# Softmax sums of layer 0 in rows by 128-token chunk, with a stored output bias, in a two-layer attention, int8 and expert kernel

## The chip, the cores and the metric

One core of one Trainium2 chip runs the whole program. The metric is the device time of one execution in microseconds (us), as the median over several. The engines are named as in the profile: PE (TensorE), DVE (VectorE), ACT (ScalarE), POOL (GpSimd), and SP, which here only issues transfers.

## What is computed

4096 tokens of 512 numbers go through four residual steps: a local cross-attention (16 heads; a token attends to the four context rows that end at its segment), an int8 linear layer, a full cross-attention over 128 context rows, and a top-1 mixture of eight experts with 256 slots each.

```python
x = x + L0_xattn(layernorm(x), ctx, seg)          # out = softmax(q k / sqrt(32)) v @ Wo.T
x = x + L0_ffn(layernorm(x), rhs)                 # int8: round(lhs / lhs_scale) @ q_rhs, scaled back
x = x + L1_xattn(layernorm(x), ctx, ctx)          # with biases; out = ctx @ out_w.T + out_b
x = x + L1_ffn(layernorm(x))                      # experts

def L1_ffn(x):
    probs = softmax(x @ w_switch + b_switch)
    routes = probs.argmax(-1)
    ...
    h = relu(einsum('ecd,edh->ech', buf_e, w1) + b1[:, None, :])
    y = einsum('ech,ehd->ecd', h, w2) + b2[:, None, :]
    out = where(keep[:, None], y_flat[slot], x)
    return out * scale[:, None]
```

## The kernel before

Each layer's 4096 tokens are cut into eight superblocks of 512 tokens (four chunks j of 128); superblocks s = 0 to 7 are layer 0, 8 to 15 layer 1 (LAST = 15). A loop over i from -2 to 14 is a software pipeline, written out for each engine: in stage i the engines work on five superblocks at once. X = i+2 gets its layer norm and transposes, F = i+1 its q projection and the row maxima, i itself the scores, exponentials and weighted sums, O = i-1 the division by the softmax sums, the output projection and the residual, and TT = i-2 its tail: the int8 layer in layer 0, the routing in layer 1. Behind the loop the last superblocks drain, and then eight experts of four units each run, bound by PE. Every engine executes its own list in the order written; semaphores connect them. Products of full precision are made of three matmuls (helper lines L302 to L304) of a high and a low part; the "low" helpers on DVE (q_low, c_low, wo_low) make the low parts.

The softmax sums. In `weighted(s, m)` (PE, four head groups m) each of the four heads g of a group adds the exponentials over the 128 keys with a stationary matrix `ones_sum[:, m, :]` of 128x32, in which columns 8m to 8m+7 are one (L1721). All four m accumulate in `sum_bank`, whose rows 32g + 8m to 8m+7 then all hold the sums of head (g, m) for 512 tokens: every sum stands there eight times. `inverse(s, h)` on DVE (L1174) takes the reciprocal of all 128 rows in two halves of 256 columns. `inverse_rows(s)` on SP stores every eighth row, 16 rows of 2 KB, to a scratch in DRAM and loads it back broadcast over the 32 rows of a head into `c_full`, which `c_scale` (L1187) multiplies with the unnormalised result `c_raw`. `c_low` (L1193) follows, then PE's `project_out`.

The bias of layer 1's output projection, `bo_sb`, lies in the front of `zrow`; it is loaded in stage 7. In layer 0 the tail ends with `add_residual(s, j)` on POOL (L608), which gives the new x; SP stores that to `x2_scratch`, and loads it back for layer 1 twice, as input (`xa`) and as residual (`xb`, by `bias_rows`). In layer 1 `bias_xb(s, j)` on POOL (L614) adds the bias to each 128x512 chunk of `xb` before `residual(s, j)` on DVE (L1209) adds it to the projection. In a stage POOL does: the second half of tail_root(TT) (reciprocal root of the variance, L529 and L532), the four bias_xb of O in layer 1, add_residual of TT in layer 0, x_root(X), two small copies, the set shapes of X for the segment mask (`sets`, L512 to L523, layer 0 only), and the first half of tail_root(O).

`x_shifts` (L1036) makes the shift of the layer norm that ACT's `x_norm` (L735) needs. `results(e)` ends an expert:

```python
dve.wait_ge(e_y, NU * (e + 1))
...
for r in range(RT):
    v.tensor_tensor(y_sb[:, r, :], y_bank[r][:, :], b2_sb[:, :], ALU.add).then_inc(e_yb, 1)
v.tensor_copy(tok_id[:, :], tok[:, :, D].bitcast(i32)).then_inc(e_id, 1)
for r in range(RT):
    ...
    v.scalar_tensor_tensor(y_sb[:, r, :], y_sb[:, r, :], tok[:, r, D + 1:D + 2], tok[:, r, 0:D],
                           ALU.mult, ALU.add).then_inc(e_yout, 1)
```

POOL's `scatter` (L672) then writes the two halves of 128 rows to their tokens.

Of the kernel before, what the change touches and what calls it, by code (L numbers as in the profile page):

```python
# [40 lines left out]
def build(nc, x, ctxT, segT, seg, wq0, wkv0, wo0, rhs, wqkv1, bq1, bk1, bv1, wo1, bo1,  # L41
# [14 lines left out]
    with ctx:  # L56
# [45 lines left out]
        ones_sum = sb("ones_sum", [KEYS, KC, HD], fp32)  # L102
        q_sets = sb("q_sets", [P, 2, SUP], bf16)
# [24 lines left out]
        zrow = sb("zrow", [P, ROW], fp32)  # L128
        amax, lscale, linv = sb("amax", [P, NSUB], fp32), sb("lscale", [P, NSUB], fp32), sb("linv", [P, NSUB], fp32)
# [20 lines left out]
        bo_sb = zrow[:, 0:D]  # L150
# [107 lines left out]
        o_done, res_done, xb_biased = sem("o_done"), sem("res_done"), sem("xb_biased")  # L258
# [4 lines left out]
        x2_store = [sem(f"x2_store{j}") for j in range(NSUB)]  # L263
        rt_done, rt_evac, r_log, r_log_evac, r_lt, r_lt_evac = (
# [13 lines left out]
        e_y, e_yb, e_yout, e_id, y_store = sem("e_y"), sem("e_yb"), sem("e_yout"), sem("e_id"), sem("y_store")  # L278
# [49 lines left out]
        def _(sp):  # L328
# [29 lines left out]
            load(bv_sb[:, :], bv1.to_broadcast([P, D]), ld_w["bv"])  # L358

# [35 lines left out]
            def inverse_rows(s):  # L395
                sp.wait_ge(inv_done, 2 * (s + 1))
                load(inv_dram[s % 2, :, :].rearrange("g (m n) -> (g m) n", m=KC), inv[0:P:8, :], inv_store)
                sp.wait_ge(inv_store, 16 * (s + 1))
                wait(sp, o_done, NSUB * s)
                if s == 0:  # L400
                    sp.wait_ge(rhs_T, 1)
                for g in range(HPC):
                    load(c_of(s)[0][head(g), :, :].rearrange("p m n -> p (m n)"),
                         inv_dram[s % 2, g:g + 1, :].to_broadcast([HD, KC * SUP]), invb_load)
# [10 lines left out]
            for i in range(-2, NS - 1):  # L415
# [31 lines left out]
                if real(TT):  # L447
                    bias_rows(O, NSUB - 1)
                    for j in range(NSUB):
# [48 lines left out]
        def _(pool):  # L498
# [71 lines left out]
            step(g_.memset(ones_sum[:, :, :], 0.0))  # L570
# [39 lines left out]
            def bias_xb(s, j):  # L610
                pool.wait_ge(xb_load[j], 16 * (s + 1))
                if s == NSUP and j == 0:
                    pool.wait_ge(ld_w["bo"], 16)
                g_.tensor_tensor(xb[:, j, :], xb[:, j, :], bo_sb, ALU.add).then_inc(xb_biased, 1)  # L614
# [11 lines left out]
            for i in range(-2, NS - 1):  # L626
# [57 lines left out]
        def _(act):  # L684
# [327 lines left out]
        def _(dve):  # L1012
# [1070 lines left out]
```

## Time and profile before

| | |
|---|---|
| runs | 1237.12, 1239.06, 1244.24 us; median 1239.06 |
| the profiled execution | 1237.12 us, its span 1235.4 us, mean granted PE clock 0.977 |
| busy: PE, PEld, DVE, ACT, POOL | 1146.3 us (93%), 847.8 (69%), 900.8 (73%), 676.0 (55%), 297.5 (24%) |
| layer-0 stages 2 to 8 | 48.0 to 49.0 us each |
| stage 9 (481 to 532.6 us) | 51.6 us |
| layer-1 stages 10 to 14 | 45.6 to 46.4 us each |
| last superblocks (762 to 850 us) | 88 us |
| experts (850 to 1235 us) | 385 us, PE busy 369.5 |

A busy PE is not PE at its peak, and PE's weight loads (PEld) overlap its matmuls. In the rows below, a time in brackets is how long the engine stood idle before the row, and what released it. Stage i is counted by the loop; its stretches are read from DVE's row maxima and reciprocals.

### The profile page before, as it was taken

The page shows a single profiled execution, that of the slowest core. Times are in us where ns is not written, and L with a number is a line of the kernel's source. Part 1 is how long each engine was busy: PE and PEld are TensorE (multiplying, and loading weights), DVE is VectorE, ACT ScalarE, POOL GpSimd, SP SyncE. Part 2 cuts the span into 40 slices and gives each one's busy share as a digit, 9 for nine tenths or more (in the row PEclk, how much of TensorE's full clock was granted, in tenths as well). Part 3 has the DMA queues.
Part 4 walks back from the last instruction along what each step waited for, and adds up shares of the span by engine and source line. Part 5 has one row for each costly group of instructions (what it writes and reads, how often), then busy time and mean ns, then how long its engine had stood idle before and what let it go on. Part 6 is the DMA issues. An engine that isn't in the chain of part 4 may idle for free.

```text
span 1235.4 us, 23428 instructions
## 1 busy us (share of the span) xinstructions
PE 1146.3 (93%) x8848; PEld 847.8 (69%) x8864; DVE 900.8 (73%) x1548; ACT 676.0 (55%) x1038; POOL 297.5 (24%) x315
## 2 busy tenths in 40 slices
PE   6889999999999999899999999884999999999996
PEld 5655656656656556566666666463999999999995
DVE  5667978887788788979989988585565665665662
ACT  3354566566575665655655654542565565565561
POOL 7330342423420211412232231242020110210210
PEclk9799999999999999999999999995999999999998
DMA  9113145243241531332352342457645945944810
GB/s 318 43 35 112 27 130 158 71 161 107 93 150 33 163 112 44 113 104 87 87 173 75 87 116 71 138 189 250 225 148 207 321 152 189 330 157 176 314 39 18
DMA packets 84637, 170.59 MB, mean 138 GB/s; under 512 B 9139, under 2 KB 9779, under 8 KB 82624
## 3 DMA queue, kind: packets, MB, share of 16 engines
q1 hardware_dynamic: 80704, 161.15, 40.0%
q0 software_dynamic: 3840, 8.18, 1.8%
q8 instruction: 60, 0.98, 0.3%
q14 instruction: 33, 0.27, 0.1%
HBM read 139.63 MB, written 34.14 MB: 141 GB/s over the span
## 4 chain that ended last, share of the span: by engine, by line
PE 57%; DVE 27%; issue 6%; ACT 4%; DMA 3%; POOL 1%; SPq 1%; DVEq 0%; POOLq 0%; ACTq 0%
PE bank L302 14%; PE bank L304 14%; PE bank L303 14%; DVE negm L1114 10%; PE bank L1689 3%; DVE inv L1174 2%; DMA c_full<-inv_scratch 2%; DVE cT_lo L1193 2%; PE bank L1769 2%; DVE xs L1209 1%; DVE amax L1233 1%; PE bank L1717 1%; PE bank L1585 1%; ACT probs L701 1%; DVE xT_lo L1154 1%
## 5 line engine op out<-in xcount | busy, mean ns | idle before, releaser
L701 ACT ACTIVATE probs<-bank 128x512 f32<-128x512 f32 x256 | 131.8, 602 | 73.3 <-PE bank L1696 73.3
L1114 DVE TENSOR_REDUCE negm<-bank 128x4 f32<-128x512 f32 x256 | 158.5, 682 | 11.3 <-PE bank L1652 10.1
L302 PE MATMUL bank<-tT_hi,w_hi 128*128 128x256 f32 x512 | 145.8, 285 | 1.5 <-DVE tT_lo L1509 1.5
L304 PE MATMUL bank<-tT_hi,w_lo 128*128 128x256 f32 x512 | 145.8, 285 | 0.0
L303 PE MATMUL bank<-tT_lo,w_hi 128*128 128x256 f32 x512 | 145.8, 285 | 0.0
L1503 DVE TENSOR_TENSOR w_lo<-w_raw,w_hi 128x2048 fp32r<-128x2048 f32 x32 | 73.3, 2290 | 71.5 <-ACT w_hi L964 71.5
L672 POOL DMA_INDIRECT out<-y_sb,tok_id x16 | 41.5, 2592 | 340.4 <-DVE y_sb L1535 338.0
L302 PE MATMUL bank<-xT_hi,wq_hi 128*128 128x512 f32 x256 | 108.7, 425 | 6.5 <-DVE xn L1243 3.4
L964 ACT ACTIVATE w_hi<-w_raw 128x2048 fp32r<-128x2048 f32 x32 | 61.2, 1913 | 84.2 <-PE bank L304 84.2
L302 PEld LDWEIGHTS bank<-tT_hi,w_hi 128*128 128x128 f32 x512 | 99.2, 194 | 3.0 <-issue 1.9
L304 PE MATMUL bank<-xT_hi,wq_lo 128*128 128x512 f32 x256 | 101.1, 395 | 0.0
L303 PE MATMUL bank<-xT_lo,wq_hi 128*128 128x512 f32 x256 | 101.0, 395 | 0.0
L302 PE MATMUL bank<-w_hi,h_hi 128*128 128x512 f32 x256 | 100.5, 393 | 0.0
L302 PE MATMUL bank<-wo_hi,cT_hi 128*128 128x512 f32 x240 | 100.5, 419 | 0.0
L303 PEld LDWEIGHTS bank<-tT_lo,w_hi 128*128 128x128 f32 x512 | 99.2, 194 | 1.2
L303 PE MATMUL bank<-w_lo,h_hi 128*128 128x512 f32 x256 | 100.0, 390 | 0.0
L304 PE MATMUL bank<-w_hi,h_lo 128*128 128x512 f32 x256 | 99.7, 389 | 0.0
L304 PEld LDWEIGHTS bank<-tT_hi,w_lo 128*128 128x128 f32 x512 | 99.1, 194 | 0.0
L304 PE MATMUL bank<-wo_hi,cT_lo 128*128 128x512 f32 x240 | 94.0, 392 | 0.0
L303 PE MATMUL bank<-wo_lo,cT_hi 128*128 128x512 f32 x240 | 93.8, 391 | 0.0
L1498 DVE TENSOR_TENSOR w_lo<-w_raw,w_hi 128x2048 fp32r<-128x2048 f32 x32 | 73.2, 2286 | 7.3 <-ACT w_hi L959 7.0
L762 ACT ACTIVATE xn<-xs,t_shift,t_rstd 128x512 f32<-128x512 f32 x56 | 42.6, 807 | 64.4 <-DVE t_shift L1226 64.4
(252 smaller groups left out, 2608.3 us busy)
## 6 DMA issues: line engine op xcount, KB each, us to landing
w_raw<-in_w SPq DMA_DIRECT2D x64, 1024.0 KB, 11.5
c_full<-inv_scratch SPq DMA_DIRECT2D x60, 256.0 KB, 4.5
xa<-in_x SPq DMA_DIRECT2D x32, 256.0 KB, 5.9
xb<-in_x SPq DMA_DIRECT2D x32, 256.0 KB, 2.8
x_scratch<-xs SPq DMA_DIRECT2D x32, 256.0 KB, 3.1
xa<-x_scratch SPq DMA_DIRECT2D x32, 256.0 KB, 5.1
xb<-x_scratch SPq DMA_DIRECT2D x32, 256.0 KB, 2.9
out<-xn SPq DMA_DIRECT2D x24, 256.0 KB
```

Of the source, the lines that this page charges most:

```text
L302: nc.tensor.matmul(out, a_hi, b_hi, start=start, stop=False)
L303: nc.tensor.matmul(out, a_hi, b_lo, start=False, stop=False)
L304: return nc.tensor.matmul(out, a_lo, b_hi, start=False, stop=stop)
L672: pool.indirect_dma_start(out, bass.IndirectOffsetOnAxis(ap=tok_id[:, r:r + 1], axis=0), y_sb[:, r, :], None, bounds_check=T - 1, oob_is_e ...
L701: a.activation(probs[:, g, :], st_bank[g][:, :], ACT.Exp).then_inc(exp_done, 1)
L762: a.activation(xn_of(s)[:, j, :], xs_of(s)[:, j, 0:D], ACT.Identity, bias=t_shift[:, j:j + 1], scale=t_rstd[:, j:j + 1]).then_inc(tn_done, 1)
L964: a.activation(w2_hi[:, u % 2, :, :], w2_raw[:, u, :, :], ACT.Copy).then_inc(w_hi_done[1], 1)
L1114: v.tensor_reduce(negm[:, :, g, m], r_bank(m, g)[:, :].rearrange("p (j k) -> p j k", j=NSUB), AX.X, ALU.max, negate=True).then_inc(max_don ...
L1174: v.reciprocal(inv[:, half], sum_bank[:, half]).then_inc(inv_done, 1)
L1498: v.tensor_tensor(w1_lo[:, u % 2, :, :], w1_raw[:, u, :, :], w1_hi[:, u % 2, :, :].bitcast(fp32), ALU.subtract).then_inc(w_lo_done[0], 1)
L1503: v.tensor_tensor(w2_lo[:, u % 2, :, :], w2_raw[:, u, :, :], w2_hi[:, u % 2, :, :].bitcast(fp32), ALU.subtract).then_inc(w_lo_done[1], 1)
L1689: t.matmul(st_bank[g][:, :], kk[head(g), L, b, m, :], qq[head(g), m, :], start=(n == 0), stop=False)
```

## The change

Seven parts. (1) In layer 0 the sums of a head are made by 16 matmuls of 128 columns: chunk j of 128 tokens gets rows of its own in the first 128 columns of `sum_bank` (8m + j and 8m + j + 4 of each 32), by a window of 32 columns that slides over `ones_row`, which has two ones. The reciprocal covers 128x64 twice, all 128 rows of 512 bytes are stored to a scratch `inv_chunks`, and the loads take the four chunks of a head as 2 KB runs. (2) POOL's bias_xb goes. In the layer-0 tail `add_bias` writes x plus the bias into `xn`; SP stores it to `x2b_scratch`, and layer 1's `xb` is loaded from there. `bo_sb` has its own buffer and is loaded at the start. ACT's tail_norm waits for that store, since `xn` must be free. (3) `wo_low(1)` on DVE moves behind two dequantisations in stage 9. (4) `x_shifts` moves ahead of a row maximum in stage -1. (5) `results` multiplies b2 with the scale and adds the tokens while the products still run, and then scales each bank out of PSUM; the first half no longer waits for the second. (6) PE's next expert waits for these last instructions (e_yout). (7) POOL sets up `ones_row` at the start.

```diff
 def inverse_rows(s):
     sp.wait_ge(inv_done, 2 * (s + 1))
-    load(inv_dram[s % 2, :, :].rearrange("g (m n) -> (g m) n", m=KC), inv[0:P:8, :], inv_store)
+    if layer(s) == 0:
+        load(inv_chunks[s % 2, :, :, :].rearrange("g m (r n) -> (g m r) n", r=2 * NSUB), inv[:, 0:P],
+             inv_store)
+    else:
+        load(inv_dram[s % 2, :, :].rearrange("g (m n) -> (g m) n", m=KC), inv[0:P:8, :], inv_store)
...
+        if layer(s) == 0:
+            load(c_of(s)[0][head(g), :, :],
+                 inv_chunks[s % 2, g:g + 1, :, 0:SUP].to_broadcast([HD, KC, SUP]), invb_load)
...
 def bias_rows(s, j):
     sp.wait_ge(res_done, NSUB * (s - 1) + j + 1)
-    load_x(s, j, xb, xb_load)
+    if layer(s) == 0:
+        load_x(s, j, xb, xb_load)
+    else:
+        sp.wait_ge(x2b_store[j], 16 * (s - NSUP + 1))
+        load(xb[:, j, :], x2b_tiles[NSUB * (s - NSUP) + j, :, :], xb_load[j])
...
+                    for j in range(NSUB if layer(TT) == 0 else 0):
+                        n = NSUB * TT + j
+                        sp.wait_ge(x2b_done, n + 1)
+                        load(x2b_tiles[n, :, :], xn[:, j, :], x2b_store[j])
...
+            step(g_.memset(ones_row[:, :], 0.0))
+            g_.memset(ones_row[:, HD:HD + 1], 1.0)
+            g_.memset(ones_row[:, HD + NSUB:HD + NSUB + 1], 1.0)
...
-def bias_xb(s, j):
-    pool.wait_ge(xb_load[j], 16 * (s + 1))
+def add_bias(s, j):
+    pool.wait_ge(x2_done, NSUB * s + j + 1)
...
-    g_.tensor_tensor(xb[:, j, :], xb[:, j, :], bo_sb, ALU.add).then_inc(xb_biased, 1)
+    g_.tensor_tensor(xn[:, j, :], xs0[:, j, 0:D], bo_sb[:, :], ALU.add).then_inc(x2b_done, 1)
...
-                if real(O) and layer(O) == 1:
-                    for j in range(NSUB):
-                        bias_xb(O, j)
                 if int8_tail:
                     for j in range(NSUB):
                         add_residual(TT, j)
+                    for j in range(NSUB):
+                        add_bias(TT, j)
...
 def inverse(s, h):
-    half = slice(SUP // 2 * h, SUP // 2 * (h + 1))
+    n = P if layer(s) == 0 else SUP
+    half = slice(n // 2 * h, n // 2 * (h + 1))
...
 def results(e):
-    dve.wait_ge(e_y, NU * (e + 1))
...
-    for r in range(RT):
-        v.tensor_tensor(y_sb[:, r, :], y_bank[r][:, :], b2_sb[:, :], ALU.add).then_inc(e_yb, 1)
     v.tensor_copy(tok_id[:, :], tok[:, :, D].bitcast(i32)).then_inc(e_id, 1)
+    for r in range(RT):
+        v.scalar_tensor_tensor(tok[:, r, 0:D], b2_sb[:, :], tok[:, r, D + 1:D + 2], tok[:, r, 0:D],
+                               ALU.mult, ALU.add).then_inc(e_yb, 1)
     for r in range(RT):
         dve.wait_ge(e_yb, RT * e + r + 1)
-        v.scalar_tensor_tensor(y_sb[:, r, :], y_sb[:, r, :], tok[:, r, D + 1:D + 2], tok[:, r, 0:D],
+        if r == 0:
+            dve.wait_ge(e_y0, e + 1)
+        else:
+            dve.wait_ge(e_y, NU * (e + 1))
+        v.scalar_tensor_tensor(y_sb[:, r, :], y_bank[r][:, :], tok[:, r, D + 1:D + 2], tok[:, r, 0:D],
                                ALU.mult, ALU.add).then_inc(e_yout, 1)
...
 def weighted(s, m):
...
-    for g in range(HPC):
+    for g in range(HPC if L == 1 else 0):
         mm = t.matmul(sum_bank[head(g), :], ones_sum[:, m, :], probs[:, g, :],
                       start=(m == 0), stop=(m == KC - 1), tile_position=(0, HD * g))
+    for j in range(NSUB if L == 0 else 0):
+        first = HD - 2 * NSUB * m - j
+        for g in range(HPC):
+            mm = t.matmul(sum_bank[head(g), 0:P], ones_row[:, first:first + HD], probs[:, g, cols128(j)],
+                          start=(m == 0 and j == 0), stop=(m == KC - 1 and j == NSUB - 1),
+                          tile_position=(0, HD * g))
```

POOL's list in a layer-0 stage, from the second tail_root(TT) to the first instruction of the set shapes; xs and xn are the tail's x and its normalised rows, negm a row of constants. Before:

```order
L529 TENSOR_SCALAR t_var_eps<-t_mean_var 128x2
L532 TENSOR_TENSOR t_rstd<-t_var_eps,eps_half 128x2
L608 TENSOR_TENSOR xs<-xs,xn 128x512 x4
L529 TENSOR_SCALAR var_eps<-mean_var 128x4
L532 TENSOR_TENSOR rstd<-var_eps,eps_half 128x4
L602 COPY negm<-ln_hi 128x16
```

and now:

```order
L550 TENSOR_SCALAR t_var_eps<-t_mean_var 128x2
L553 TENSOR_TENSOR t_rstd<-t_var_eps,eps_half 128x2
L632 TENSOR_TENSOR xs<-xs,xn 128x512 x4
L638 TENSOR_TENSOR xn<-xs,bo_sb 128x512 x4
L550 TENSOR_SCALAR var_eps<-mean_var 128x4
L553 TENSOR_TENSOR rstd<-var_eps,eps_half 128x4
```

Four adds stand between add_residual and x_root.

DVE's list in stage 9, from the row maxima to the layer-norm statistics; cT_lo is c_low, xn<-bank the dequantisation. Before:

```order
L1114 TENSOR_REDUCE negm<-bank 128x4 x4
L1164 SCALAR_TENSOR_TENSOR qT_lo<-bank,bq_sb,qT_hi 128x512
L1065 TENSOR_TENSOR wo_lo<-xs,wo_hi 128x2048
L1193 TENSOR_TENSOR cT_lo<-c_full,cT_hi 128x512 x2
L1243 SCALAR_TENSOR_TENSOR xn<-bank,lscale,rscale 128x512 x2
L1193 TENSOR_TENSOR cT_lo<-c_full,cT_hi 128x512 x2
L1031 BN_STATS moments<-xa 128x6 x4
```

and now:

```order
L1131 TENSOR_REDUCE negm<-bank 128x4 x4
L1181 SCALAR_TENSOR_TENSOR qT_lo<-bank,bq_sb,qT_hi 128x512
L1211 TENSOR_TENSOR cT_lo<-c_full,cT_hi 128x512 x2
L1262 SCALAR_TENSOR_TENSOR xn<-bank,lscale,rscale 128x512 x2
L1082 TENSOR_TENSOR wo_lo<-xs,wo_hi 128x2048
L1211 TENSOR_TENSOR cT_lo<-c_full,cT_hi 128x512 x2
L1048 BN_STATS moments<-xa 128x6 x4
```

The weight split wo_lo moved behind two of c_low and the two dequantisations.

DVE's list in stage -1, from the copy of v; shift is x_shifts. Before:

```order
L1053 COPY v_sb<-bank 128x512
L1161 TENSOR_TENSOR qT_lo<-bank,qT_hi 128x512
L1114 TENSOR_REDUCE negm<-bank 128x4 x4
L1036 SCALAR_TENSOR_TENSOR shift<-mean_var,rstd 128x4
L1161 TENSOR_TENSOR qT_lo<-bank,qT_hi 128x512
```

and now:

```order
L1070 COPY v_sb<-bank 128x512
L1178 TENSOR_TENSOR qT_lo<-bank,qT_hi 128x512
L1053 SCALAR_TENSOR_TENSOR shift<-mean_var,rstd 128x4
L1131 TENSOR_REDUCE negm<-bank 128x4 x4
L1178 TENSOR_TENSOR qT_lo<-bank,qT_hi 128x512
```

The shift stands ahead of the four row maxima.

## Rows read from the trace of the kernel before

**Rows 1.** The page, part 4: shares of the span by engine.

```profile
PE 57%; DVE 27%; issue 6%; ACT 4%; DMA 3%; POOL 1%; SPq 1%; DVEq 0%; POOLq 0%; ACTq 0%
```

**Rows 2.** Windows: stretch, length, PE, PEld, DVE, ACT, POOL busy, PEclk, DMA.

```profile
43.00:59.00 16.00, 12.21 (x87) 9.10 (x84) 8.14 (x13) 7.54 (x13) 4.37 (x3) 0.58 0.28 83
...
236.20:285.00 48.80, 46.85 (x420) 29.94 (x421) 39.12 (x71) 30.22 (x53) 17.37 (x18) 1.00 0.36 115
```

**Rows 3.** Waits of PE, 532 to 762 us: total us, times, longest.

```profile
PE bank L1793 <- ACT c_raw L721: 2.3, 5, 0.5
PE bank L1689 <- DVE negm L1114: 1.5, 3, 0.6
```

**Rows 4.** Three lines by source line; durations in ns, min/median/max.

```profile
L1174 DVE RECIPROCAL inv<-bank x32: 1690/1720/1758, 100.9 to 803.9; 128x256 f32<-128x256 f32 x32
...
L1239 DVE RECIPROCAL linv<-lscale x16: 165/166/168, 150.9 to 503.3; 128x2 f32<-128x2 f32 x16
...
L1805 PE MATMUL bank<-rq,wsw_sb x128: 269/273/297, 559.0 to 829.2; 128*32 128x128 f32 x128
```

**Rows 5.** Timeline of DVE, a layer-0 stage: start us, us, engine line op.

```profile
259.78 2.50 DVE L1187 TENSOR_TENSOR c_full<-c_raw,c_full 128x512 f32<-128x512 f32 x4 [0.42 <-DMA c_full<-inv_scratch]
263.35 2.48 DVE L1114 TENSOR_REDUCE negm<-bank 128x4 f32<-128x512 f32 x4 [1.08 <-PE bank L1652]
...
284.38 0.69 DVE L1161 TENSOR_TENSOR qT_lo<-bank,qT_hi 128x512 fp32r<-128x512 f32 x1 [4.89 <-ACT qT_hi L707]
```

**Rows 6.** Timeline of PE, stage 1.

```profile
104.43 0.63 PE L1840 MATMUL bank<-ident,c_full 128*128 128x128 f32 x4 [0.82 <-DVE inv L1174]
```

**Rows 7.** Timeline of DVE, stage 8.

```profile
457.49 2.50 DVE L1187 TENSOR_TENSOR c_full<-c_raw,c_full 128x512 f32<-128x512 f32 x4 [1.77 <-DMA c_full<-inv_scratch]
```

**Rows 8.** The chain of waits, 540 to 625 us; columns: start, length, what.

```profile
572.08 0.86 PE bank L1721 x8
...
604.91 1.01 PE bank L1805 x32
```

**Rows 9.** Timeline of DVE and POOL, layer-1 stage 10.

```profile
549.47 3.78 POOL L614 TENSOR_TENSOR xb<-xb,zrow 128x512 f32<-128x512 f32 x3
549.53 1.25 DVE L1223 COPY xs<-t_rstd 128x2 f32<-128x2 f32 x1 [1.25 <-POOL t_rstd L532]
...
555.82 3.62 DVE L1187 TENSOR_TENSOR c_full<-c_raw,c_full 128x512 f32<-128x512 f32 x4 [0.45 <-DMA c_full<-inv_scratch]
```

**Rows 10.** Timeline of POOL, the same stage.

```profile
269.25 3.00 POOL L608 TENSOR_TENSOR xs<-xs,xn 128x512 f32<-128x512 f32 x2 [10.71 <-DVE xn L1243]
275.71 0.25 POOL L529 TENSOR_SCALAR var_eps<-mean_var 128x4 f32<-128x4 f32 x1 [3.46 <-DVE mean_var L1026]
...
283.79 2.02 POOL L523 TENSOR_SCALAR q_sets<-seg_f,set_top 128x512 bf16<-128x512 f32 x1
289.77 0.25 POOL L529 TENSOR_SCALAR t_var_eps<-t_mean_var 128x2 f32<-128x2 f32 x1 [3.96 <-DVE t_mean_var L1217]
```

**Rows 11.** Timeline of DVE and PE, stage 9.

```profile
510.88 2.97 DVE L1065 TENSOR_TENSOR wo_lo<-xs,wo_hi 128x2048 fp32r<-128x2048 f32 x1
...
516.93 0.77 PE L302 MATMUL bank<-xT_hi,wq_hi 128*128 128x512 f32 x1 [3.44 <-DVE xn L1243]
```

**Rows 12.** Timeline of POOL, DVE and PE at the start.

```profile
39.23 1.93 POOL L512 TENSOR_SCALAR seg_f<-seg_row 128x512 f32<-128x512 int32 x1
...
41.50 0.54 DVE L1036 SCALAR_TENSOR_TENSOR shift<-mean_var,rstd 128x4 f32<-128x4 f32 x1
...
45.55 1.94 PE L1608 MATMUL bank<-ident,xa 128*128 128x128 f32 x8 [2.39 <-ACT xa L735]
```

**Rows 13.** Timeline of DVE and POOL at the end.

```profile
1224.10 1.29 DVE L1531 TENSOR_TENSOR y_sb<-bank,b_sb 128x512 f32<-128x512 f32 x2 [7.72 <-PE bank L304]
...
1225.38 1.41 DVE L1535 SCALAR_TENSOR_TENSOR y_sb<-y_sb,tok 128x512 f32<-128x512 f32 x2
...
1228.28 0.97 POOL L672 DMA_INDIRECT out<-y_sb,tok_id  x1 [0.31 <-issue]
```

More of the change, by code:

```diff
@@ L49, in build @@
     inv_dram = nc.dram_tensor("inv_scratch", [2, HPC, KC * SUP], fp32, kind="Internal").ap()
+    inv_chunks = nc.dram_tensor("inv_chunks", [2, HPC, KC, 2 * SUP], fp32, kind="Internal").ap()
+    x2b_dram = nc.dram_tensor("x2b_scratch", [T, D], fp32, kind="Internal").ap()
     x_tiles = x.rearrange("(n p) d -> n p d", p=P)
+    x2b_tiles = x2b_dram.rearrange("(n p) d -> n p d", p=P)
     x2_tiles = x2_dram.rearrange("(n p) d -> n p d", p=P)
@@ L102, in build @@
         ones_sum = sb("ones_sum", [KEYS, KC, HD], fp32)
+        ones_row = sb("ones_row", [KEYS, 2 * HD], fp32)
         q_sets = sb("q_sets", [P, 2, SUP], bf16)
@@ L128, in build @@
         zrow = sb("zrow", [P, ROW], fp32)
+        bo_sb = sb("bo_sb", [P, D], fp32)
         amax, lscale, linv = sb("amax", [P, NSUB], fp32), sb("lscale", [P, NSUB], fp32), sb("linv", [P, NSUB], fp32)
@@ L263, in build @@
         x2_store = [sem(f"x2_store{j}") for j in range(NSUB)]
+        x2b_done, x2b_store = sem("x2b_done"), [sem(f"x2b_store{j}") for j in range(NSUB)]
         rt_done, rt_evac, r_log, r_log_evac, r_lt, r_lt_evac = (
@@ L358, in _ @@
             load(bv_sb[:, :], bv1.to_broadcast([P, D]), ld_w["bv"])
+            load(bo_sb[:, :], bo1.to_broadcast([P, D]), ld_w["bo"])
             w1_u = w1.rearrange("e (k p) (u f) -> e u p k f", p=P, u=NU)
@@ L752, in tail_norm @@
                 if s <= NSUP:
-                    wait(act, x2_done, NSUB * (s - 1) + j + 1)
+                    wait(act, x2b_store[j], 16 * s)
                 elif s == LAST - 1:
@@ L1197, in residual @@
                 dve.wait_ge(o_done, NSUB * s + j + 1)
+                dve.wait_ge(xb_load[j], 16 * (s + 1))
                 if layer(s) == 0:
-                    dve.wait_ge(xb_load[j], 16 * (s + 1))
                     wait(dve, x2_store[j], 16 * s)
+                    wait(dve, x2b_done, NSUB * (s - 1) + j + 1)
                     if s == 0:
@@ L1366, in _ @@
                         q_low(F, 1)
-                    if i == NSUP + 1:
-                        wo_low(1)
                     if oo:
@@ L1377, in _ @@
                         dequantise(TT, 3)
+                    if i == NSUP + 1:
+                        wo_low(1)
                     if oo:
@@ L1396, in _ @@
                         q_low(F, 2)
+                    if i == -1:
+                        x_shifts(X)
+                    if fr:
                         row_max(F, 1)
-                    if xx and not route_tail:
+                    if xx and i > -1 and not route_tail:
                         x_shifts(X)
@@ L2021, in second @@
                 if u == 0:
-                    wait(pe, e_yb, RT * e)
+                    wait(pe, e_yout, RT * e)
                 for r in range(RT):
@@ L2027, in second @@
                                  u == 0 and f == 0, u == NU - 1 and f == UC - 1)
+                    if r == 0 and u == NU - 1:
+                        mm.then_inc(e_y0, 1)
                 mm.then_inc(e_y, 1)
```

25 lines of the change are left out of this document (9 added, 16 removed).

## The prediction

> **What bounds the kernel now.** I read the chain of waits first, then the windows by stage, then the waits and timelines of the stages that the change touches. The chain [rows 1] is 57% TensorE (PE) and 27% VectorE (DVE). A steady layer-0 stage lasts 48.80 us, of which PE works 46.85 [rows 2]: PE bounds it and stands idle for only 1.95 us, so DVE time saved there comes back only where PE waits for just that DVE instruction. The layer-1 stages are chained through DVE and the transfer of the inverse sums; their PE waits are grouped in [rows 3]. The profiled execution took 1237.1 us, 1.9 below the median of 1239.06, and my sum is made against it. A change under 0.5%, 6.2 us, can't be told from none here.
>
> **Softmax sums in rows of their own, layer 0.** On DVE the two reciprocals of a superblock shrink from 128x256 to 128x64. 256 columns take 1720 ns and 2 take 166 [rows 4]: 6.12 ns a column, so 166 + 62 x 6.12 = 545 ns for 64. Per superblock 2 x (1.72 - 0.55) = 2.3 us of DVE go, in eight of them. Who gets them? In the steady stage the next stops are c_scale, which waits 0.42 for the transfer of c_full, and row_max, which waits 1.08 for PE's row scores [rows 5]. DVE moved 2.3 us forward waits for PE 2.3 us longer: I give **0** to the superblocks behind stages 2 to 7. Two places differ. In stage 1 PE itself waits 0.82 for the reciprocal [rows 6]: **-0.8**. In stage 8 c_scale waits 1.77 for c_full [rows 7], which then lands earlier; the row scores of PE that row_max needs follow close behind, so of a gain between 0 and 1.8 I take **-0.5**. The inverse is stored from 128 partitions and read back in runs of 2 KB where it was 8 KB; I cost this at nothing, because the 2.3 us above come ahead of the same transfer and cover it. Without that cover it costs what c_scale then waits longer.
>
> On PE a set of 4 matmuls of 512 columns becomes 16 of 128. The old set (8 rows in the trace, each fp32 matmul being two) holds the chain for 0.86 us. The nearest row has the same shape as the new ones: the routing logits, 32 rows of 128x32 weights by 128 columns, hold it for 1.01 [rows 8]. So +0.15 a set is the lower end. The upper end comes from the logits' single rows, which last 273 ns each [rows 4]: the logits do not accumulate, while the new sums add up in the same 128 columns of each of four row groups; eight dependent rows one after the other would be 8 x 0.273 = 2.2 us, +1.3 a set. I take the lower end, since the old sums accumulate too and hold the chain for much less than their own durations. With 4 sets a stage that is 0.6 us against 1.95 of waits; I charge **+0.8** over all stages. One page speaks against the change here: the Trainium skill, "TensorE: Matmul & The Clock Gate", section "Wait — 56ns, not 53.3ns?", says that with hardware decoding off the sequencer spends about 62 ns on each matmul. By that, an estimate from that page, 32 rows would take 2.0 us and the sum would be some 21 us higher; the logits' 1.01 us for 32 rows does not agree with it.
>
> **Stored bias.** The 32 adds of 128x512 on GpSimd (POOL) are not fewer; they move from layer 1, where they ran on xb ahead of the residuals, to the layer-0 tail. What they cost in layer 1: three of them start at 549.47, right behind t_rstd, and last 1.26 each; beside them a DVE copy of 128x2 takes 1.25 us (the next but one as well), and beside the fourth c_scale takes 3.62 us where it takes 2.50 in layer 0 [rows 5, 9]. If a lone one takes the 0.17 us of the 128x2 reciprocal [rows 4], DVE is thus 2.2 us late with t_shift, and 1.1 late with c_scale. The late t_shift holds ScalarE's normalisation and its copy of c_raw behind it, and for that PE waits 2.3 us in five stages; the late c_scale holds the row maxima, for which PE waits 1.5 us in three [rows 3]. These waits go and nothing else there moves PE: **-3.8**. More than that would need the chain through the transfer of c_full to shorten too, which starts from a reciprocal that layer 1 keeps; less, down to 0, if that transfer binds alone. In the last two superblocks the same lock occurs; I leave it out of the sum and in the range.
>
> What they cost in layer 0: add_bias stands behind add_residual and ahead of x_root. Add_residual ends at 272.25, four adds last 4 x 1.26 = 5.0, so x_root can start at 277.3 instead of 275.71, 1.6 later, and the set shapes behind it end at 287.4 instead of 285.8. The next POOL work that DVE waits for is tail_root at 289.77: 2.4 us are left [rows 10]. x_shift on DVE comes up to 1.6 us later, plus at most one POOL instruction of the sets (about 2 us) if that holds it; behind it DVE stands idle for 4.89 us until ScalarE delivers q_hi [rows 5]. Both are covered: **0**. With that cover gone, it is 1.6 us in each of eight stages, 13 us. During the added adds DVE does batch statistics and a reduction out of PSUM, so little is there to be held. The 32 stores of 256 KB lie on SP behind the stores of x2 and ahead of the loads of xb, and the add ends before residual(O,0), for which those loads wait anyway; they cost nothing unless POOL is late. The wait of tail_norm for the store ends a stage ahead.
>
> **wo_low in stage 9.** Before, a 2.97 us weight split stands ahead of c_low and the dequantisation, and PE waits 3.44 us for the latter [rows 11]. After, PE's wait shrinks by up to 2.97, but wo_low and c_low then run beside POOL's residual and bias adds, and the row maxima that PE needs next are not earlier, for DVE has the same work to do ahead of them. Gain up to 2, loss up to 1.5 (three DVE instructions each held by one add, less what they were held before): **0**.
>
> **x_shift at the start.** PE waits 2.39 us for the normalised x, which waits for x_shift at 41.50, behind row_max [rows 12]. Ahead of row_max it could run at 39.1, 2.4 earlier; I take half of it as gain, since ScalarE has q_hi between the normalised tiles, and that still waits for PE. But a POOL instruction of 1.93 us starts at 39.23, and x_shift was itself stretched to 0.54 beside one [rows 12]. If POOL gets there first, x_shift runs at 41.2 and the gain is 0.3. Midway: **-0.8**.
>
> **Experts' results.** Behind the last matmul DVE now does two adds (1.29), a cast and two multiply-adds (1.41) before the second scatter starts at 1228.28 [rows 13]. After the change the tokens and b2 are combined while PE still works, the first row is finished ahead of the end, and one multiply-add of some 0.7 remains: done at 1224.10 + 0.7 = 1224.8. The second scatter then starts between 1225.1 (0.3 behind it) and 1225.7 (if the first one is still in the way): **-2.9**. In the other experts PE is busy with the next hidden layer; 0.
>
> **Sum:** -0.8 - 0.5 + 0.8 - 3.8 - 0.8 - 2.9 = -8.0, so 1237.1 - 8.0 = **1229.1 us**.
>
> **The rivals.**
> - *The sums are dear on PE* (slower than before). At 2.2 us a set, +1.3 x 4 = 5.2 a stage, less 1.95 of waits, is 3.2 in each of eight stages, 26 us: 1229 - 1 + 26 = 1254. It turns into a loss when a set lasts over about 1.6 us (8.8 us of other gains in eight stages are 1.1 a stage, with the waits 3.05, by four 0.76 over the old 0.86). For it: no row shows sixteen short matmuls adding up in one place. Against: the logits' 1.01. Chance 0.04.
> - *The sums are bound by issue* (slower). If each of the 32 rows needed as long as each of the old set's 8 in 0.86 us, 0.108, a set would last 3.4 us, +2.6 x 4 = 10.4 a stage, less 1.95, by eight 68: 1296. Against: again the logits, 32 rows in 1.01. Chance 0.01. The page named above is about the same place; by its figure the estimate would be 1249.
> - *Layer 1 keeps its waits*, because the transfer of c_full binds alone, and the start gains 0.3. Then -3.8 and -0.5 fall away: 1233.4, and 1236 if the end gives less as well. For it: the inverse, its store and the transfer are on the chain in layer 1. Chance 0.17: no measurable change.
> - *The clock does not fall.* From 43 to 59 us PE works 12.21 us at a mean granted clock of 0.58 of full speed [rows 2], behind the wait for xa. If that shorter wait kept it at the upper of its levels, 12.21 x 0.42 = 5.1 us would be the most; DVE's work beside it leaves half, 2.5, and stage 9 could add 2: 1225. Chance 0.15.
> - *POOL is late in layer 0*: the cover named above is not there, +1.6 x 8 = 13: 1242. Chance 0.07.
> - *The forecast*: 0.56.
>
> **How the numbers follow.** Faster by over 0.5%, that is under 1232.9: forecast and clock, 0.71. Within: layer 1 and most of the late POOL, 0.22. Slower, over 1245.3: dear sums and a bad late POOL, 0.07. The range from 1220.5 to 1237 holds the forecast with its open terms (stage 9 by 2 either way, the end by 0.3, layer 1 down to nothing) and the clock's case; it leaves out dear sums and late POOL.
>
> **What would show it.** Right: reciprocals near 0.55 us, the new set of sums near 1.0 us on the chain, no wait of PE for c_raw in layer 1 and c_scale back at 2.5, layer-0 stages still 48 to 49 us, the end from last matmul to last scatter under 2 us. Wrong: layer-0 stages over 50 us with PE busier (the sums) or with x_root or t_rstd named as releasers (POOL); layer-1 stages still 45.6 to 46.4 us; PE waiting for row maxima in stage 9.

## The result, and the profile after

The changed kernel takes 1223.98 us (median; 1222.7 to 1224.6) beside 1238.09 us of the kernel before in the same set of runs: a ratio of 0.9886, with a 95% interval of 0.986 to 0.9912. Its profiled execution took 1224.6 us, 12.5 below the profiled one of before; the spans differ by 12.5 as well (1222.9 and 1235.4). The medians differ by 14.1: the profiled execution of the changed kernel is the slowest of its four, the one of before the second fastest of its four.

The page of the changed kernel, parts 1 and 4:

```profile
PE 1146.3 (94%) x9632; PEld 869.4 (71%) x9632; DVE 862.8 (71%) x1548; ACT 675.9 (55%) x1038; POOL 272.2 (22%) x318
...
PE 62%; DVE 26%; issue 5%; ACT 4%; POOL 1%; DMA 1%; SPq 0%; DVEq 0%; POOLq 0%; ACTq 0%
```

PE is as busy as before, with 784 more matmul rows in the trace; DVE lost 38 us, and PE's share of the chain rose from 57% [rows 1] to 62%. DMA's fell from 3% to 1%.

To see where the 12.5 us come from, I cut both executions at the same instruction: the first reciprocal of each superblock's softmax sums on DVE (16 of them), the start of the experts, their last matmul and the last scatter. The times are cut to 0.1 us, and the differences are good to about that.

| stretch | before, us | after, us | difference | the prediction's term |
|---|---|---|---|---|
| start to the reciprocal of stage 1 | 100.9 | 98.9 | -2.0 | -0.8 (x_shift) |
| stage 1 | 50.1 | 49.3 | -0.8 | -0.8 |
| stages 2 to 8 | 341.7 | 341.0 | -0.7 | -0.5 (stage 8), +0.8 (sums on PE) |
| stage 9 | 50.2 | 51.0 | +0.8 | 0 (wo_low) |
| stages 10 to 14 | 228.1 | 222.2 | -5.9 | -3.8 |
| to the last reciprocal | 31.2 | 29.6 | -1.6 | not in the sum |
| to the experts, and through them | 421.5 | 421.6 | +0.1 | 0 |
| last matmul to last scatter | 4.6 | 2.1 | -2.5 | -2.9 |

One of the stages 2 to 8, stage 6, takes 50.6 us in both executions; the 48.0 to 49.0 us given ahead of the prediction hold for the other six. Stage 9 is 50.2 us by this cut and 51.6 by the row maxima, as it was given there.

The windows of the start and of four of these stretches, of before and then of the changed kernel (columns as in [rows 2]):

```profile
38.00:60.00 22.00, 17.70 (x159) 13.44 (x156) 11.68 (x19) 8.93 (x15) 9.09 (x8) 0.69 0.20 60
247.90:296.70 48.80, 46.85 (x420) 29.93 (x421) 39.12 (x70) 30.21 (x51) 17.00 (x17) 1.00 0.37 116
492.70:542.90 50.20, 44.58 (x334) 28.41 (x335) 42.31 (x70) 32.16 (x52) 15.66 (x14) 0.97 0.27 81
542.90:771.00 228.10, 220.17 (x1870) 148.71 (x1869) 200.53 (x464) 125.79 (x226) 65.68 (x68) 1.00 0.36 106
771.00:802.20 31.20, 27.02 (x226) 14.96 (x224) 18.27 (x41) 17.38 (x33) 6.46 (x6) 0.95 0.46 131
```

```profile
38.00:60.00 22.00, 18.78 (x168) 14.11 (x168) 11.80 (x20) 9.77 (x16) 9.21 (x8) 0.77 0.19 60
245.10:293.60 48.50, 47.16 (x518) 32.58 (x517) 36.99 (x71) 30.10 (x51) 22.38 (x21) 1.00 0.44 138
489.20:540.20 51.00, 45.16 (x333) 28.07 (x333) 41.10 (x69) 31.88 (x52) 16.11 (x14) 0.97 0.32 99
540.20:762.40 222.20, 218.53 (x1872) 148.92 (x1871) 184.57 (x464) 126.43 (x227) 37.27 (x48) 1.00 0.37 109
762.40:792.00 29.60, 25.42 (x225) 14.84 (x224) 15.09 (x42) 17.26 (x33) 0.93 (x2) 1.00 0.45 136
```

The second row is a steady layer-0 stage: DVE works 2.1 us less and POOL 5.4 more, and the stage is 0.3 us shorter: nearly nothing. In the fourth, the five layer-1 stages, DVE works 16 us less and POOL 28 less, and here the time moves.

The new sums on PE, in the timeline of the changed kernel (L1743 the weighted values, L1752 the sums, L1691 what follows), and the reciprocals by form:

```profile
241.12 1.06 PE L1743 MATMUL bank<-probs,v_sb 128*32 128x512 f32 x8
242.00 1.06 PE L1752 MATMUL bank<-probs,ones_row 128*32 128x128 f32 x32
242.99 0.66 PE L1691 MATMUL bank<-ident,negm 128*128 128x128 f32 x4
```

```profile
L1192 DVE RECIPROCAL inv<-bank x32: 494/1124/1758, 98.9 to 793.6; 128x64 f32<-128x64 f32 x16, 128x256 f32<-128x256 f32 x16
```

From start to start, 32 rows of sums take 0.99 us. The 8 rows of before hold the chain for 0.86 [rows 8]; by the same measure, from their start to the next row's, they took 0.97 to 0.98 in the trace of before:

```profile
244.83 1.04 PE L1721 MATMUL bank<-probs,ones_sum 128*32 128x512 f32 x8
245.81 0.65 PE L1665 MATMUL bank<-ident,negm 128*128 128x128 f32 x4
```

The small reciprocal takes 0.49 us.

### The profile page after: what moved, and what is told of

Same layout as the page of the kernel before. It is cut to its first block, busy times and chain, and to the rows that moved or that the text cites. A ratio compares the mean times of both kernels' runs of the same rounds, so it can differ in the third digit from the quotient of the medians.

```text
span 1222.9 us, 25066 instructions
## 1 busy us (share of the span) xinstructions
PE 1146.3 (94%) x9632; PEld 869.4 (71%) x9632; DVE 862.8 (71%) x1548; ACT 675.9 (55%) x1038; POOL 272.2 (22%) x318
## 4 chain that ended last, share of the span: by engine, by line
PE 62%; DVE 26%; issue 5%; ACT 4%; POOL 1%; DMA 1%; SPq 0%; DVEq 0%; POOLq 0%; ACTq 0%
PE bank L308 15%; PE bank L310 14%; PE bank L309 14%; DVE negm L1131 10%; PE bank L1715 3%; PE bank L1801 2%; DVE cT_lo L1211 2%; DVE inv L1192 2%; PE bank L1743 2%; DVE amax L1252 2%; DVE xs L1228 2%; PE bank L1611 1%; DVE xT_lo L1171 1%; PE bank L1747 1%; PE bank L1672 1%
## 5 line engine op out<-in xcount | busy, mean ns | idle before, releaser
L310 PE MATMUL bank<-xT_hi,wq_lo 128*128 128x512 f32 x256 | 101.0, 394 | 0.0
L309 PE MATMUL bank<-xT_lo,wq_hi 128*128 128x512 f32 x256 | 100.9, 394 | 0.0
L689 POOL DMA_INDIRECT out<-y_sb,tok_id x16 | 16.5, 1028 | 363.2 <-DVE y_sb L1561 327.6
L738 ACT ACTIVATE c_raw<-bank 128x512 f32<-128x512 f32 x62 | 36.8, 593 | 69.5 <-PE bank L1743 69.5
```

Of the source, the lines that this page charges most:

```text
L309: nc.tensor.matmul(out, a_hi, b_lo, start=False, stop=False)
L310: return nc.tensor.matmul(out, a_lo, b_hi, start=False, stop=stop)
L738: a.activation(raw_of(s, m), pv_bank[:, :], ACT.Copy).then_inc(craw_done, 1)
```

## The experiments

Each kernel below is the changed kernel with one edit. Single runs of one kernel scatter by 2 to 9 us, as much as most edits move or more, and the changed kernel's own median was 1223.98 us in one set of runs and 1225.44 in a later one. So each is read in its profiled execution, by the same cuts as in the table, and the median stands beside. That is one execution of each kernel; where a stretch changes with the granted clock from execution to execution, the text says so. (A granted clock of 1.00 is full speed throughout a stretch.)

**The bias added in layer 1 again.**

```diff
-    load(xb[:, j, :], x2b_tiles[NSUB * (s - NSUP) + j, :, :], xb_load[j])
+    load_x(s, j, xb, xb_load)
...
-    g_.tensor_tensor(xn[:, j, :], xs0[:, j, 0:D], bo_sb[:, :], ALU.add).then_inc(x2b_done, 1)
+    g_.tensor_tensor(xb[:, j, :], xb[:, j, :], bo_sb[:, :], ALU.add).then_inc(xb_biased, 1)
```

> The changed kernel with the bias added in layer 1 again (bias_xb on POOL, xb loaded from x2_scratch, no add_bias, no x2b stores); all else as changed. Theory A (POOL's adds hold DVE in layer 1, and cost nothing in layer 0): the time rises by 5.9 us of stages 10 to 14 and 1.7 us of the last superblocks, to about 1231.5; layer-0 stages stay within 0.3 us of 48.5; PE waits for c_raw in layer 1 come back (2.3 us). Theory B (layer 1 gains because everything in front of it comes earlier, not from the adds): within 2 us of 1224. Theory C (the adds cost in layer 0 as well, hidden by the shorter reciprocals): layer-0 stages shorten, and the time rises by less than 5.

Median 1229.17 us, ratio to before 0.9924 (0.9894 to 0.9954). Windows of a layer-0 stage and of stages 10 to 14, and PE's waits in the latter:

```profile
242.60:291.50 48.90, 47.03 (x516) 32.57 (x518) 36.92 (x71) 30.08 (x51) 16.97 (x17) 1.00 0.38 116
539.60:767.00 227.40, 220.68 (x1872) 149.25 (x1871) 200.58 (x464) 125.88 (x227) 67.06 (x68) 1.00 0.36 106
```

```profile
PE bank L1823 <- DVE xs L1226: 2.7, 5, 0.6
PE bank L1823 <- ACT c_raw L737: 2.3, 5, 0.5
PE bank L1741 <- DVE negm L1130: 0.8, 1, 0.8
PE bank L1713 <- DVE negm L1130: 0.7, 1, 0.7
```

Stages 10 to 14 take 227.4 us, 5.2 of the 5.9 are back, with the 2.3 us of waits for c_raw and 0.7 for row maxima (L1713); the changed kernel has neither, and it has the other two rows as well (2.7 and 0.8). The layer-0 stage does not get shorter without the adds (48.9, with them 48.5); stages 2 to 8 together take 341.3 us without them and 341.0 with them. So theory A holds for these stages of both layers. Its 1.7 us in the last superblocks came too (31.2 us there), but three kernels below that keep the stored bias take 31.2 as well, so that is no evidence for it.

**Only the adds, for nobody.** In stages 10 to 14 POOL does four adds where bias_xb stood, into a buffer that no one reads. In a first form each waited for the one before:

```diff
+    for j in range(NSUB):
+        pool.wait_ge(xb_load[j], 16 * (O + 1))
+        pool.wait_ge(dum, NSUB * (O - NSUP - 1) + j)
+        g_.tensor_tensor(zrow[:, 0:D], bo_sb[:, :], bo_sb[:, :], ALU.add).then_inc(dum, 1)
```

> The changed kernel with four extra POOL adds of 128x512 in each of stages 10 to 14, at the place where bias_xb stood and waiting for the same loads, into a buffer that nobody reads; no engine waits for them. Theory A (the adds hold DVE because both want the same access to SBUF): the 5.9 us of the layer-1 stages come back, about 1229.9, with DVE's 128x2 copy at 1.25 us beside them and c_scale at 3.6. Rival (DVE's residual waited for the biased xb, so it is the wait and not the add): no change, 1224.

Median 1229.06 us, near theory A's 1229.9, but not by its mechanism: in the profiled execution the five stages take 223.5 us, only 1.3 more. DVE's first instruction was held for 1.00 us, the two behind it not at all, and PE has no wait for c_raw. I put that down to the gap between two adds, in which DVE gets in; the two forms also differ in their sources, and no run parts the two. Beside the fourth add c_scale takes 3.3 to 3.4 us where it takes 2.50 in the changed kernel, and PE waits for row maxima as it doesn't there:

```profile
PE bank L1723 <- DVE negm L1139: 1.0, 3, 0.6
```

So this form shows the second half of the prediction's term, the late c_scale, alone. The second form writes three buffers back to back:

```diff
+        g_.tensor_tensor((seg_n[:, :], seg_f[:, :], zrow[:, 0:D], seg_n[:, :])[j], bo_sb[:, :], bv_sb[:, :],
+                         ALU.add).then_inc(dum, 1)
```

> The changed kernel with four extra POOL adds in each of stages 10 to 14 at the place of bias_xb, the first three now back to back into three different buffers (in the run before, the second waited for the first, and a DVE instruction slipped in between, so DVE was held once for 1.0 us and not twice). No engine waits for them. Theory A (two holds of 1.25 us push t_shift 2.2 us back, and with it ScalarE's copy of c_raw): stages 10 to 14 take 45.6 us each where they take 44.6, 5 us in all, and PE's waits of 0.45 for c_raw are back. Rival (what DVE's residual waited for decides, not the held instructions): the stages stay at 44.6 to 44.9.

Median 1229.6 us. DVE's timeline in one stage of the changed kernel, and in the same stage of this one:

```profile
591.70 0.17 DVE L1242 COPY xs<-t_rstd 128x2 f32<-128x2 f32 x1 [1.25 <-POOL t_rstd L553]
...
591.85 0.16 DVE L1245 SCALAR_TENSOR_TENSOR t_shift<-t_mean_var,t_rstd 128x2 f32<-128x2 f32 x1
...
597.30 2.50 DVE L1205 TENSOR_TENSOR c_full<-c_raw,c_full 128x512 f32<-128x512 f32 x4 [1.95 <-DMA c_full<-inv_scratch]
```

```profile
591.60 1.25 DVE L1251 COPY xs<-t_rstd 128x2 f32<-128x2 f32 x1 [1.25 <-POOL t_rstd L553]
...
592.84 1.25 DVE L1254 SCALAR_TENSOR_TENSOR t_shift<-t_mean_var,t_rstd 128x2 f32<-128x2 f32 x1
...
597.35 3.60 DVE L1214 TENSOR_TENSOR c_full<-c_raw,c_full 128x512 f32<-128x512 f32 x4
```

PE in the same stages, again the changed kernel first:

```profile
595.83 1.09 PE L1825 MATMUL bank<-ident,xn 128*128 128x128 f32 x8
596.67 0.48 PE L308 MATMUL bank<-xT_hi,wq_hi 128*128 128x512 f32 x1
```

```profile
595.72 0.66 PE L1834 MATMUL bank<-ident,xn 128*128 128x128 f32 x4
596.85 0.63 PE L1834 MATMUL bank<-ident,xn 128*128 128x128 f32 x4 [0.47 <-ACT c_raw L747]
597.49 0.50 PE L308 MATMUL bank<-xT_hi,wq_hi 128*128 128x512 f32 x1
```

The five stages take 226.6 us, 4.4 more, with nobody waiting for the adds. Nearly all of a stage's delay arises at this one place: eight transposes that ran through are cut in two. From their start to the next matmul it is 0.84 us in the one and 1.77 in the other: 0.93 lost, while the row says 0.47 idle. In the five stages the same distance is longer by 0.90, 0.93, 0.93, 0.90 and 0.66 us, 4.3 in all, where the rows sum to 2.3. PE's waits for row maxima do not come back beside them, though c_scale lasts 3.60; I take them to be covered, with PE already late. Theory A holds, and here the row's bracket is half of what the wait costs.

**The sums as before.**

```diff
-    for g in range(HPC if L == 1 else 0):
+    for g in range(HPC):
...
-    n = P if layer(s) == 0 else SUP
+    n = SUP
```

> The changed kernel with the softmax sums of layer 0 as before (4 matmuls of 512 columns, reciprocals of 128x256, 16 rows stored). Theory A (as predicted: the shorter reciprocals gain 0.8 us in stage 1 and about 0.5 in stage 8, the sums on PE cost at most 0.8): the time rises by 0.5 to 1.3, to 1224.5 to 1225.3. Rival (the sums of 16 matmuls cost PE more than the reciprocals give): the time falls below 1223.

Median 1227.27 us. Stage 1 takes 50.1 us (49.3 in the changed kernel), stages 2 to 8 together 341.6 (341.0, nearly all of it in stage 8). That is +1.4, just above theory A's 0.5 to 1.3. The 0.8 of stage 1 is clear only at a granted clock of 1.00: there it took 50.1 us in both profiles with the old sums and 49.3 in seven with the new ones; in three more with the new ones it took 50.7, at 0.97. The median is 2 us above the forecast, and the sums do not explain that: in this execution the granted clock fell to 0.96 in stage 12, which took 47.5 us and not 44.6, and stage 9 and the last superblocks are longer by 1.9 and 1.6; the sums of layer 0 have no part in these.

**wo_low back ahead of c_low, and earlier still.**

```diff
+    if i == NSUP + 1:
+        wo_low(1)
     if oo:
         c_low(O, 0)
         c_low(O, 1)
...
-    if i == NSUP + 1:
-        wo_low(1)
```

> The changed kernel with wo_low(1) ahead of c_low(0, 1) again in stage 9. Theory A (the move turned PE's wait for the dequantisation into a later wait for the row maxima and put the fall of the clock behind it, a loss of 0.9 us from the reciprocal of stage 9 to that of stage 10): the time falls by 0.9, to about 1223. Rival B (the loss comes from the added adds on POOL beside c_low, the move gains): the time rises by 1 to 3 us, to 1225 to 1227.

Median 1222.11 us; stage 9 takes 49.1 us at a granted clock of 1.00, 1.9 less than in the changed kernel, where 0.9 was expected. PE's waits in that stage, of the changed kernel:

```profile
516.94 0.50 PE L308 MATMUL bank<-wo_hi,cT_hi 128*128 128x512 f32 x1 [0.72 <-DVE cT_lo L1211]
522.77 0.51 PE L1715 MATMUL bank<-qT_hi,kT_hi 32*128 32x512 f32 x4 [3.01 <-DVE negm L1131]
```

and with wo_low back:

```profile
509.93 0.47 PE L308 MATMUL bank<-xT_hi,wq_hi 128*128 128x512 f32 x1 [1.68 <-DVE xn L1262]
519.28 0.51 PE L1715 MATMUL bank<-qT_hi,kT_hi 32*128 32x512 f32 x4 [0.97 <-DVE negm L1131]
```

The move had turned the wait of 3.44 us for the dequantisation [rows 11] into one of 3.01 for the row maxima. But with the adds out of layer 1, the wait that the move was to remove is only 1.68. POOL no longer adds the bias at 509 us, so the residual adds of the first half (L608, L632) come early and no longer stand beside wo_low and c_low, which takes 1.28 us for two where it took 2.35. Before the change:

```profile
510.41 4.56 POOL L608 TENSOR_TENSOR xs<-xs,xn 128x512 f32<-128x512 f32 x2
513.77 2.35 DVE L1193 TENSOR_TENSOR cT_lo<-c_full,cT_hi 128x512 fp32r<-128x512 f32 x2
```

and with wo_low back:

```profile
494.49 2.53 POOL L632 TENSOR_TENSOR xs<-xs,xn 128x512 f32<-128x512 f32 x2 [1.43 <-DVE xn L1262]
507.84 1.28 DVE L1211 TENSOR_TENSOR cT_lo<-c_full,cT_hi 128x512 fp32r<-128x512 f32 x2
```

Several short waits cost less than one long one, and the difference is the clock: PE is idle for 6.0 us of this stage with wo_low back and for 5.8 in the changed kernel, but works 43.1 us in the one and 45.2 in the other, where the granted clock is 0.65 for 4.3 us behind the wait of 3.01. The other form puts wo_low ahead of c_scale, where DVE waits for c_full:

```diff
+    if i == NSUP + 1:
+        wo_low(1)
     if oo:
         for m in range(KC):
             c_scale(O, m)
```

> The changed kernel with wo_low(1) still earlier, ahead of c_scale in stage 9, where DVE waits 0.9 to 2.3 us for c_full. Theory A (DVE's row maxima bind stage 9, and this wait is free for 2.3 us of work): against wo_low ahead of c_low, whose stage lasted 49.1 us from reciprocal to reciprocal, another 0.5 to 1.5 us go: 47.6 to 48.6, time about 1221. Rival (the first row maxima come late by up to 1.4 us and PE waits there): the same stage as there or up to 1 us longer.

Median 1221.9 us. Windows of stage 9, wo_low ahead of c_low first, then ahead of c_scale:

```profile
486.40:535.50 49.10, 43.12 (x333) 27.34 (x334) 40.21 (x70) 32.02 (x52) 14.07 (x14) 1.00 0.35 104
```

```profile
490.90:538.20 47.30, 43.12 (x333) 27.35 (x334) 40.03 (x69) 32.02 (x52) 14.09 (x14) 1.00 0.36 107
```

A stage of 47.3 us, a little below what was expected. This one was run again beside the changed kernel on one chip:

> The changed kernel once more, beside the next one on the same chip. If its profiled tail from the reciprocal of the last but one superblock to that of the last takes 31.2 us, as in the kernel before and in four of the eight kernels run so far, then the 1.6 us that the first profile showed there are not the change's but the clock's; if 29.6 again, that stays open. The start: the granted clock from 38 to 60 us between 0.77 and 1.00. Time 1224 to 1228.

> The changed kernel with wo_low(1) ahead of c_scale in stage 9, once more. Theory A (stage 9 lasts 47.3 us where the changed kernel's lasts 51.0): 3 to 4 us below the run beside it. Rival (given back to the clock later): within 1 us of it.

The changed kernel: median 1225.44 us, ratio to before 0.9895 (0.9877 to 0.9913). With wo_low ahead of c_scale: 1219.94 us, 0.9855 (0.9839 to 0.9872). The medians are 5.5 us apart, more than the 3 to 4 expected. In the profiles stage 9 takes 52.0 and 47.4 us, and the difference is kept within 0.8 us to the end. The intervals do not overlap; this version beats both kernels. In the changed kernel's profile the stretch to the last reciprocal takes 29.6 us again, and the clock from 38 to 60 us is 0.77.

**x_shifts behind the row maxima again.**

```diff
-    if i == -1:
-        x_shifts(X)
     if fr:
         row_max(F, 1)
-    if xx and i > -1 and not route_tail:
+    if xx and not route_tail:
         x_shifts(X)
```

> The changed kernel with x_shifts behind the row maxima in stage -1 again. Theory A (the gain at the start comes from this move): PE's wait for the normalised x is 2.4 us again where it is 1.2, and the first reciprocal of stage 1 starts 1.2 to 2.0 us later than in the changed kernel's runs (96.2 to 98.9 so far): the time about 1225.5. Rival (the start varies from run to run by 2 us, and the move gives nothing): PE's wait is 2.4 us and the first reciprocal still starts before 97.

Median 1228.76 us. The window of the start, this kernel, and PE's wait in the changed kernel (44.50) and here (45.78):

```profile
38.00:60.00 22.00, 17.74 (x160) 13.54 (x160) 11.74 (x20) 9.06 (x15) 9.29 (x8) 0.69 0.20 60
```

```profile
44.50 1.22 PE L1634 MATMUL bank<-ident,xa 128*128 128x128 f32 x8 [1.21 <-ACT xa L752]
```

```profile
45.78 1.94 PE L1632 MATMUL bank<-ident,xa 128*128 128x128 f32 x8 [2.34 <-ACT xa L752]
```

DVE's shift in the changed kernel, and the POOL instruction that it had to come ahead of:

```profile
39.24 0.15 DVE L1053 SCALAR_TENSOR_TENSOR shift<-mean_var,rstd 128x4 f32<-128x4 f32 x1
39.35 1.93 POOL L533 TENSOR_SCALAR seg_f<-seg_row 128x512 f32<-128x512 int32 x1
```

The reciprocal of stage 1 starts at 101.0 us, as before the change (100.9). In the ten profiles with the move it starts between 95.9 and 99.9, and the granted clock from 38 to 60 us is 0.77 to 1.00 where it is 0.69 without. From these transposes to that reciprocal it is 55.2 to 55.4 us at 0.69 (the two profiles without the move), 54.4 to 54.6 at 0.77 (five), 53.1 to 53.2 at 0.92 (two) and 51.6 to 51.7 at 1.00 (three). Theory A holds; how much it is changes from execution to execution with the clock.

**The experts' results as before.**

```diff
+    dve.wait_ge(e_y, NU * (e + 1))
+    for r in range(RT):
+        v.tensor_tensor(y_sb[:, r, :], y_bank[r][:, :], b2_sb[:, :], ALU.add).then_inc(e_yb, 1)
...
-    v.scalar_tensor_tensor(y_sb[:, r, :], y_bank[r][:, :], tok[:, r, D + 1:D + 2], tok[:, r, 0:D],
+    v.scalar_tensor_tensor(y_sb[:, r, :], y_sb[:, r, :], tok[:, r, D + 1:D + 2], tok[:, r, 0:D],
```

> The changed kernel with the experts' results as before. Theory A (only the last expert's tail shortens): from the last matmul to the second scatter 4.6 us where it is 2.1, everything else the same: the time +2.5, about 1226.5. Rival (the other experts gain too, because PE's next expert and the scatters come earlier): the stretch from the experts' start to the last matmul gets longer by over 0.5 us, the time +3 or more.

Median 1228.38 us. From the last matmul row (1215.08) to the second scatter (1220.09) it is 5.0 us; from the experts' start to that row 367.0 (367.5 in the changed kernel, 367.1 before). So the other experts gain nothing, and theory A holds, with 2.9 us where it had 2.5. The end of the changed kernel, DVE and POOL:

```profile
1211.40 0.75 DVE L1561 SCALAR_TENSOR_TENSOR y_sb<-bank,tok 128x512 f32<-128x512 f32 x1 [3.67 <-PE bank L310]
1214.12 0.75 DVE L1561 SCALAR_TENSOR_TENSOR y_sb<-bank,tok 128x512 f32<-128x512 f32 x1 [1.97 <-PE bank L310]
```

```profile
1213.34 0.97 POOL L689 DMA_INDIRECT out<-y_sb,tok_id  x1 [35.59 <-issue]
1215.75 0.97 POOL L689 DMA_INDIRECT out<-y_sb,tok_id  x1 [1.44 <-DVE y_sb L1561]
```

## Why the prediction held, and where its terms were off

The time fell, as forecast, and its median of 1223.98 us lies within the range from 1220.5 to 1237; the sum forecast -8.0 us against the profiled execution, 1229.1, and the profiles differ by 12.5. Of the 4.5 between them, about 2 are a term that was mis-sized (layer 1). About 1 us of clock at the start and 1.6 in the last superblocks were in no term of the sum; that they came out on the side of the gain is luck.

- *Sums in rows of their own*: right. DVE gained 2.1 us in each layer-0 stage, and it came back in the two stages named: stage 1 gave 0.8, stage 8 gave 0.4, and stages 2 to 7 together changed by 0.3. With the sums as before, +1.4. On PE the new set costs 0.01 to 0.02 us more than the old one by start to start, so even the +0.8 was too much, and the bounds from above (2.2 and 3.4 us a set) are far off: the new matmuls add up in one place at the pace of the routing logits, 1.01 us for 32 rows on the chain [rows 8]. The small reciprocal took 0.49 us and not 0.55. The rivals of dear sums fall. The Trainium skill, "TensorE: Matmul & The Clock Gate", section "Wait — 56ns, not 53.3ns?", gives some 62 ns a matmul with hardware decoding off. The trace does not show that pace: 32 rows took 0.99 us, 31 ns each. Whether that condition holds here, no run shows.
- *Stored bias, layer 1*: right in mechanism, mis-sized. The step that failed is "for that PE waits 2.3 us in five stages". The wait was the right one, but its rows count idle time only from the modelled end of the matmul before; where a run of matmuls is cut in two, 0.47 us in the row was 0.93 from start to start, and the five together were 4.3. The other half, "for which PE waits 1.5 us in three", was near: the first form of the adds, in which only c_scale is late, costs 1.3. But the halves do not add up, since PE, late by the first, shows no wait for the second: both together returned 4.4 as adds alone, and 5.2 with the bias added in layer 1. Of the 5.9, 0.7 is stage 12 in the profile of before, 46.3 us where it is 45.6 with the bias back; what lengthened it is not shown. The rival, that the transfer of c_full binds alone, falls: c_scale now waits 1.5 to 2.5 us for it in each of the five stages, and PE does not wait behind that.
- *Stored bias, layer 0*: right. Without the adds stages 2 to 8 took 341.3 us, with them 341.0. POOL's x_root came later, and the cover was there: in the stage from 245.1 us DVE waits 0.56 us for it ahead of x_shift, and behind that still stands idle for 4.13 us until ScalarE delivers q_hi.
- *wo_low*: the step "Gain up to 2, loss up to 1.5: 0" had the mechanism, a wait for the row maxima in place of the other, and the wrong middle: it lost 0.8 in the first profile (1.8 in the second). Seven profiles have the same code in this stage, and it takes 51 to 53 us in them, at a granted clock of 0.97 down to 0.94, where the one of before took 50.2. The sign that the prediction named, PE waiting for row maxima in stage 9, is there, and what it costs is clock that the prediction did not count. I had taken PE's wait of before as given, when another part of the same change, the bias adds no longer ahead of the residual adds on POOL, removes half of it: with wo_low back, the stage is 1.1 us shorter than before the change.
- *x_shift*: mis-sized. DVE's x_shift was ahead of the POOL instruction (39.24 and 39.35 us), so the full 1.2 came that "Midway: -0.8" had set against 0.3: PE's wait fell by 1.2 us, and the transposes start 1.05 us earlier. The rest of the 2.0 goes with the clock, the rival of its own: behind the shorter wait the granted clock was 0.77 in the first profile, and 1.00 in three others.
- *Experts' results*: -2.5, not -2.9. The last multiply-add ends 1.25 us behind the start of the last matmul row, where the sum had 1.1. The scatter starts 0.88 us behind the end of that DVE instruction (1214.87 and 1215.75), where the sum took about the middle between 0.3 and 0.9; the 0.9 was for a first scatter still in the way, but that ends at 1214.31. So the end is 2.1 us and not under 2.
- *The last superblocks*: the 1.6 us there stay open. This stretch took 31.2 us at a granted clock of 0.95, or 29.6 at 1.00, and the edit does not decide which: 31.2 also in three kernels that keep the stored bias (the adds for nobody in the first form, the sums as before, wo_low ahead of c_low). What goes with it is the chip: all four kernels that ran on one chip took 31.2, all six on two others 29.6. On which chips the first profiles ran, of before (31.2) and of the changed kernel (29.6), is not on record, and the bias in layer 1 was not run on another chip; nothing shows that the change caused it.

## What to carry to other kernels

A trace's wait before a matmul can be a lower bound. In the middle of a run of transposes 0.47 us stood for 0.93, while the 0.82 of stage 1 gave 0.8 back. So compare the distance of the two neighbours' starts with that of an undisturbed place, and take the difference. When several edits go together, work out each one's wait again with the other edits in place; a wait may be gone already, and the edit made against it then only moves work to a worse place. Work on POOL costs where it holds short instructions of DVE that have readers behind them, and may cost nothing elsewhere: the same four adds beside DVE's batch statistics and row maxima in layer 0 left those at 2.46 and 2.48 us, as without them. Here moving the adds gained 4 to 5 us without one of them fewer. And look at the clock behind a wait: two versions of stage 9 left PE idle for as long, within 0.2 us, and differed by 1.9.

## What was not expected of the hardware

- A copy of 128x2 on DVE that takes 0.17 us took 1.25 beside a POOL add of 128x512, and so did the next DVE instruction but one, of 128x2 as well (0.16 alone), beside the next add; also when the adds' data were nobody's. Where each add waited for the one before, only the first was held (1.00).
- 32 fp32 rows of 128x32 by 128 columns that add up in the same 128 columns take 0.99 us, hardly more than 8 rows of 512 columns (0.97).
- The granted clock behind one and the same wait of 1.2 us at the start was 0.77, 0.92 or 1.00 over the 22 us that follow, from execution to execution; behind 2.3 to 2.4 us it was 0.69 in both profiles.
- From the end of a DVE instruction to the start of the indirect scatter that waits for it: 0.88 us for the last scatter of the changed kernel, in both of its profiles.
